# Head attention: three of four reciprocals of the softmax sums go from VectorE to GpSimd, as powers of -1

## The chip, the cores and the metric

The kernel runs on the 8 cores of one Trainium2 chip, one sequence of the batch per core, with no exchange between cores. The metric is the device time of the slowest core in microseconds (us). Every core has TensorE (PE, matrix multiplications), VectorE (DVE), ScalarE (ACT), GpSimd (POOL) and SyncE (SP, which issues the DMAs). Each engine takes its own instructions in order, and semaphores order the engines against each other.

## What is computed

A decoder of two layers on x of shape (8, 256, 512). Six stages follow each other, each of them `x = x + stage(layernorm(x))`: causal attention, a feature attention against a context, a feed-forward network in 8-bit floats, full attention, the "head" attention against the same context, and a mixture of experts. The change lies in the fifth:

```
def _L1_xattn_ref(q, k, v):
    N_HEAD = 8
    b, d, m = q.shape
    ...
    qk = jnp.einsum('bdm,bdn->bmn', qh, kh) * scale
    sm = jax.nn.softmax(qk, axis=-1)
    ret = jnp.einsum('bmn,bcn->bcm', sm, vh)
    return ret.reshape(b, c, m)
...
x = x + _L1_xattn_ref(_layernorm(x, axis=-1), ctx_2048, ctx_2048)
x = x + _L1_ffn_ref(_layernorm(x, axis=-1), L1_ffn_gate_w, ...)
```

A core has 8 heads of 32 rows each, 512 queries (the columns of x) and 512 keys. The softmax is not normalised before it is multiplied by the values: the kernel forms a numerator (values times exponentials) and a denominator (the sum of the exponentials, in every row of the head), and then divides the one by the other.

## The kernel before

The order of every engine in every stage is a list of short tokens, written by hand (PLANS). Nothing is moved by a scheduler. The head stage works in four **parts** (the "query quarters"): part v is tile u = v // 2 of x (128 rows, four heads) and half v % 2 of its columns (256 queries). Per part:

- `s` on PE (four tokens, two products each, L1346) forms scores by query in three banks that are used in turn, and `s` on DVE (L1444, eight per part) takes the maximum of each. A product that refills a bank waits for the maximum three places ahead of it (`ha_free`).
- `g` on DVE (L1454, L1456) writes the negated maxima as a pair of bf16 numbers, `r` on PE (L1356) turns them into a row, and `r` on ACT (L1410) copies it.
- `t` on PE (two tokens, L1370 and L1375) forms the scores by key, less the maximum. `t` on ACT (L1417) takes the exponentials.
- `n` on PE (two tokens, L1390) forms the numerator and the denominator in one bank. `D` on ACT (L1424) copies both, 512 columns, to `taken`, which has two buffers. The copy for part v waits for the quotient of part v - 2 (`h_quot`).
- `q` on DVE (`quotient`) takes the reciprocal of the 256 columns of sums (L1463), multiplies the numerator by it (L1465) and adds the product to x (L1467).

The parts overlap. PE's order at the place of the change is `n10 s30 r2 t20 s31 n11 s32 t21 s33 n20 r3 t30 n21 t31 n30 n31`, DVE's is `g2 q0 s300 ... s331 g3 q1 N0 X0 q2 q3 N1`. `N0` and `N1` are the statistics of the next layer norm for tiles 0 and 1 (L569, L571, L573). GpSimd turns a variance into 1 / sqrt by a power of -0.5 on one column (L585, `norm_pool`), and `X0` on DVE (L578) applies it to tile 0. The experts stage begins on PE with the transposes `T0` and `T1` of the two tiles (L624), and the fillers L607 between them only keep PE busy.

GpSimd has one order for the whole program. Its part here is `N4 N5 G L270`: the two powers for the norm ahead of the head stage, the two for the norm ahead of the experts, a memset, and then a weight conversion (L463), which subtracts in four pieces.

```
        v.wait_ge(s.h_taken, part + 1)
        nc.vector.reciprocal(h.rden, h.taken[:, part % 2, S:2 * S]).then_inc(s.h_rden, 1)
        v.wait_ge(s.h_rden, part + 1)
        nc.vector.tensor_tensor(h.quot, h.taken[:, part % 2, 0:S], h.rden, ALU.mult).then_inc(s.h_quot, 1)
```

`rden` and `quot` have one buffer each.

Of the kernel before, what the change touches and what calls it, by code (L numbers as in the profile page):

```python
# [15 lines left out]
P = 128  # L16
# [3 lines left out]
S = 256  # L20
NT = S // P
HD = 32
G = 4
# [19 lines left out]
ALU = mybir.AluOpType  # L43
ACT = mybir.ActivationFunctionType
AX = mybir.AxisListType
F32 = mybir.dt.float32
# [15 lines left out]


POOL_PIECES = 4


NORM = {"attn0": 0, "feature": 1, "mlp": 2, "attn1": 3, "head": 4, "experts": 5}
# [120 lines left out]
    "program": {  # L188
        "Pool": """
I M K N0 L011 L001 L020 L021 y0 C0 L031 C1 B0 L030 S N1 N2 L120 L141 L130 N3 y3 L140 L121 L131 L160 L151 B1 L150  # L190
L161 N4 N5 G L270 L271 L280 L281
""".split(),
    },
}
# [2 lines left out]
def order(phase, engine):  # L197
    return PLANS[phase][engine]


class Memory:


    def __init__(self, nc, ctx):
        def sb(name, shape, dt):
            return ctx.enter_context(nc.sbuf_tensor("sb_" + name, shape, dt))

        self.x = sb("x", [P, NT, H], F32)
        self.y = sb("y", [P, NT, H], F32)
        self.yhi_reg = sb("yhi_reg", [P, NT * H], BF16)  # L210
        self.ylo_reg = sb("ylo_reg", [P, NT * H], BF16)
        self.c_hi = sb("c_hi", [P, NT, H], BF16)
        self.c_lo = sb("c_lo", [P, NT, H], BF16)
        self.ct = sb("ct", [P, KC, S], F32)
        self.heads_hi = sb("heads_hi", [P, KC, S], BF16)
        self.heads_lo = sb("heads_lo", [P, KC, S], BF16)
        self.wreg = sb("wreg", [P, 2 * KC * 4 * H], BF16)
        self.freg = sb("freg", [P, 2 * 2 * STAGE_W], BF16)
        self.stage = sb("stage", [P, SLOTS, STAGE_W], F32)
        self.split = sb("split", [P, 4, KC, S], BF16)  # L220
        self.work = sb("work", [P, 8192], F32)
        self.bias_o = sb("bias_o", [P, 2, H], F32)
        self.bias_qkv = sb("bias_qkv", [P, 2, 3 * KC], F32)
        self.ident = sb("ident", [P, P], F32)
        self.ident16 = sb("ident16", [P, P], BF16)
        self.mask_qk = sb("mask_qk", [P, 2, P], BF16)
        self.mask_kq = sb("mask_kq", [P, 2, P], BF16)
        self.ones = sb("ones", [P, HD], F32)
        self.ones16 = sb("ones16", [P, P], BF16)
        self.negpad = sb("negpad", [P, 2, NT, G, HD], BF16)  # L230
        self.negrow = sb("negrow", [P, 2, S], BF16)
        self.selreg = sb("selreg", [P, 2 * P], BF16)
        self.context = sb("context", [P, NT, H], F32)
        self.gw16 = sb("gw16", [P, 2, KC, E], BF16)
        self.lane = sb("lane", [P, E], F32)
        self.gate_w = sb("gate_w", [P, KC, E], F32)
        self.bn = sb("bn", [P, NT, 6], F32)
        self.mv = sb("mv", [P, NT, 2], F32)
        self.neghalf = sb("neghalf", [P, NT], F32)
        self.var = sb("var", [P, NT], F32)  # L240
        self.rstd = sb("rstd", [P, NT], F32)
        self.rowmax = sb("rowmax", [P, 2, 8], F32)
        self.negmax = sb("negmax", [P, 2, 8, 2], BF16)
        self.small = sb("small", [P, 64], F32)
        self.banks = [ctx.enter_context(nc.psum_tensor(f"bank{i}", [P, H], F32)) for i in range(8)]

        n = 4 * KC * H
        self.w_hi = self.wreg[:, 0:n].rearrange("p (w c n) -> p w c n", w=4, c=KC)
        self.w_lo = self.wreg[:, n:2 * n].rearrange("p (w c n) -> p w c n", w=4, c=KC)
        n = 2 * KC * H  # L250
        self.qk_hi, self.qk_lo = (self.wreg[:, at:at + n].rearrange("p (w h c n) -> p w h c n", w=2, h=2, c=KC)
                                  for at in (0, 2 * n))
        f8 = self.freg[:, :].bitcast(FP8)
        self.mlp8 = f8
        self.w_gate = f8[:, 0:KC * 2 * HID].rearrange("p (c n) -> p c n", c=KC)
        self.w_down = f8[:, KC * 2 * HID:].rearrange("p (j n) -> p j n", j=HJ)

        self.yt_hi = self.yhi_reg[:, :].rearrange("p (c n) -> p c n", c=KC)
        self.yt_lo = self.ylo_reg[:, :].rearrange("p (c n) -> p c n", c=KC)
        self.y_hi = self.yhi_reg[:, :].rearrange("p (i n) -> p i n", i=NT)  # L260
        self.y_lo = self.ylo_reg[:, :].rearrange("p (i n) -> p i n", i=NT)

        ring = [self.freg[:, k * 2 * STAGE_W:(k + 1) * 2 * STAGE_W] for k in range(2)]
        ring += [self.wreg[:, k * 2 * STAGE_W:(k + 1) * 2 * STAGE_W] for k in range(2)]
        self.ring_hi = [r[:, 0:STAGE_W] for r in ring]
        self.ring_lo = [r[:, STAGE_W:2 * STAGE_W] for r in ring]
# [244 lines left out]
def identity_pool(pool, nc, m, s):  # L511

    nc.gpsimd.memset(m.ident[:, :], 0.0).then_inc(s.zeroed, 1)
    nc.gpsimd.memset(m.neghalf[:, :], -0.5).then_inc(s.zeroed, 1)
    pool.wait_ge(s.zeroed, 2)
    nc.gpsimd.affine_select(out=m.ident[:, :], in_=m.ident[:, :], compare_op=ALU.not_equal, fill=1.0, base=0,
                            pattern=[[-1, P]], channel_multiplier=1).then_inc(s.zeroed, 1)
    pool.wait_ge(s.zeroed, 3)
    nc.gpsimd.tensor_copy(m.ident16[:, :], m.ident[:, :]).then_inc(s.constants, 1)
# [62 lines left out]
def norm_pool(pool, nc, m, s, norm):  # L582
    for i in range(NT):
        pool.wait_ge(s.bn_done, BN_STEPS * (NT * norm + i + 1))
        nc.gpsimd.tensor_tensor(m.rstd[:, i:i + 1], m.var[:, i:i + 1], m.neghalf[:, i:i + 1], ALU.pow)\  # L585
          .then_inc(s.rstd_ready, 1)


def hold_pool(pool, nc, m, s, norm):
# [844 lines left out]
def head_vector(v, nc, m, s):  # L1434
    h = HeadAttention(m)

    def lower(i):
        v.wait_ge(s.hy_hi, i + 1)
        nc.vector.tensor_tensor(m.y_lo[:, i, :], m.y[:, i, :], m.y_hi[:, i, :], ALU.subtract).then_inc(s.hy_lo, 1)

    def maximum(part, n, j):
        at = 8 * part + 2 * n + j
        v.wait_ge(s.ha_full, at + 1)
        nc.vector.tensor_reduce(m.rowmax[:, part % 2, at % 8:at % 8 + 1], h.A[at % 3][:, :], AX.X, ALU.max)\  # L1444
          .then_inc(s.ha_free, 1)

    def negate(part):
        b = part % 2
        v.wait_ge(s.ha_free, 8 * part + 8)
        if part >= 2:  # L1450

            v.wait_ge(s.h_mrow, part - 1)
        top = m.rowmax[:, b, :].rearrange("p (t r) -> p t r", t=NT)
        nc.vector.tensor_scalar(m.negpad[:, b, :, :, 0], top, -1.0, None, ALU.mult).then_inc(s.h_half_max, 1)  # L1454
        v.wait_ge(s.h_half_max, part + 1)
        nc.vector.scalar_tensor_tensor(out=m.negpad[:, b, :, :, 1], in0=top, scalar=-1.0, in1=m.negpad[:, b, :, :, 0],  # L1456
                                       op0=ALU.mult, op1=ALU.subtract).then_inc(s.h_negmax, 1)

    def quotient(part):
        u, half = h.tile_and_half(part)  # L1460
        cols = slice(half * S, (half + 1) * S)
        v.wait_ge(s.h_taken, part + 1)
        nc.vector.reciprocal(h.rden, h.taken[:, part % 2, S:2 * S]).then_inc(s.h_rden, 1)  # L1463
        v.wait_ge(s.h_rden, part + 1)
        nc.vector.tensor_tensor(h.quot, h.taken[:, part % 2, 0:S], h.rden, ALU.mult).then_inc(s.h_quot, 1)  # L1465
        v.wait_ge(s.h_quot, part + 1)
        ins = nc.vector.tensor_tensor(m.x[:, u, cols], m.x[:, u, cols], h.quot, ALU.add)  # L1467
        if half:
            ins.then_inc(s.x_done, 1)

    steps = {"s": maximum, "g": negate, "y": lower, "q": quotient, **norm_steps(v, nc, m, s, h.norm)}
    for item in order("head", "DVE"):
        if item[0] == "L":
            convert_vector(v, nc, m, s, item)
        else:
            steps[item[0]](*numbers(item))
# [278 lines left out]
def program(nc, dram, out):  # L1755
    with ExitStack() as ctx:
        m, s = Memory(nc, ctx), Signals(nc, ctx)
        with nc.Block() as block:
# [23 lines left out]
            @block.gpsimd  # L1782
            def _(pool):
                steps = {
                    "I": identity_pool, "M": masks_pool, "K": ones_pool, "S": selection_pool,
                    "N": norm_pool, "y": hold_pool, "B": bias_pool, "C": context_pool,
                }
                for item in order("program", "Pool"):
                    if item[0] == "L":
                        convert_pool(pool, nc, m, s, item)  # L1790
                    elif item == "G":
                        comb_pool(nc, m, s)
                    else:
                        steps[item[0]](pool, nc, m, s, *numbers(item))
# [85 lines left out]
```

## Time and profile before

| | us |
|---|---|
| median of 3 runs (lowest, highest) | 349.6 (348.55, 350.66) |
| the profiled execution | 348.33 |
| its span on the slowest core, core 4 | 346.6 |
| spans of the 8 cores | 340.4 to 346.6 |
| head stage on core 4, from the first scores to the last copy of sums | 181.7 to 224.4 |
| busy in the span: PE, DVE, ACT, POOL | 298.5, 217.1, 184.5, 78.5 |

The profile is of one execution, and its times count from the first instruction of the core. The span is 1.7 us less than the time of that execution. PE has work for 86% of the span, but fillers are in it. GpSimd runs three instructions of 0.8 us or less between 179 and 229 us, besides a memset.

### The profile page before, as it was taken

Reading aid. Unit: us, or ns where it says so; the run is one execution under the profiler, and the core shown is the slowest. Engines: PE = TensorE matmul, PEld = TensorE weight load, DVE = VectorE, ACT = ScalarE, POOL = GpSimd, SP = SyncE. Lnnn points to the kernel's source line nnn. Section 1 sums busy time; section 2 is a strip of 40 time slices with the busy share of each in tenths; the row PEclk is TensorE's granted clock in tenths of the full one; section 3 lists DMA queues with packets and bytes.
Section 4 is the critical chain, followed back from the end, with each engine's and each line's share of the span. In section 5 each row is a group of like instructions: output and inputs, shape, how many; then the busy total and the mean of one; then the engine's idle time right before and its main releaser. Section 6 shows DMA issues by size and latency. Waiting matters only on the chain.

```text
span 346.6 us, 7684 instructions; the slowest of 8 cores (340.4 to 346.6 us)
## 1 busy us (share of the span) xinstructions
PE 298.5 (86%) x3192; PEld 201.9 (58%) x3192; DVE 217.1 (63%) x402; ACT 184.5 (53%) x282; POOL 78.5 (23%) x125
## 2 busy tenths in 40 slices
PE   2688878799985895977889999979999999999996
PEld 2466444545872584544465544569666767867782
DVE  3437547765389535256878677584776778763463
ACT  2447777747697633445524676631556645645420
POOL 5154920101200672393010000000000000037500
PEclk9999999999998999898999999999999999999999
DMA  7978859513970006808100000007265474700001
GB/s 190 293 249 233 315 162 306 217 48 119 282 269 0 0 9 243 298 2 296 72 2 0 4 2 2 2 2 275 91 213 191 145 268 167 293 2 0 3 0 61
DMA packets 10130, 46.14 MB, mean 133 GB/s; under 512 B 1376, under 2 KB 1392, under 8 KB 10096
## 3 DMA queue, kind: packets, MB, share of 16 engines
q1 hardware_dynamic: 10096, 45.65, 39.4%
q8 instruction: 25, 0.41, 0.5%
q14 instruction: 9, 0.07, 0.1%
HBM read 45.12 MB, written 0.52 MB: 132 GB/s over the span
## 4 chain that ended last, share of the span: by engine, by line
PE 58%; DVE 20%; ACT 10%; issue 5%; DMA 4%; POOL 2%; SPq 0%; ACTq 0%; DVEq 0%
PE bank L1582 19%; PE bank L1596 10%; PE bank L768 7%; PE bank L1346 3%; PE bank L1390 3%; DVE sb_work L1001 3%; PE bank L776 3%; DMA sb_stage<-attn_w 3%; PE bank L794 2%; PE bank L1370 2%; ACT sb_freg L440 2%; POOL sb_wreg L463 2%; PE bank L860 1%; DVE sb_bn L569 1%; DVE sb_wreg L449 1%
## 5 line engine op out<-in xcount | busy, mean ns | idle before, releaser
L463 POOL TENSOR_TENSOR sb_wreg<-sb_stage,sb_wreg 128x256 bf16<-128x256 f32 (+1 forms) x64 | 44.8, 734 | 127.2 <-ACT sb_wreg L438 126.5
L1582 PE MATMUL bank<-sb_yhi_reg,sb_freg 128*128 128x256 bf16 x256 | 43.6, 273 | 0.7 <-DVE sb_ylo_reg L1667 0.7
L438 ACT CAST sb_wreg<-sb_stage 128x1024 bf16<-128x1024 f32 (+1 forms) x28 | 33.9, 1230 | 8.1 <-PE bank L1596 6.3
L1582 PE MATMUL bank<-sb_ylo_reg,sb_freg 128*128 128x256 bf16 x128 | 34.9, 273 | 0.0
L607 PE MATMUL bank<-sb_ident 128*128 128x128 bf16 x440 | 29.3, 222 | 5.0 <-DVE sb_bn L569 4.7
L1582 PE MATMUL bank<-sb_yhi_reg,sb_wreg 128*128 128x256 bf16 x184 | 31.8, 273 | 1.4 <-DVE sb_work L1726 0.9
L768 PE MATMUL bank<-sb_yhi_reg,sb_wreg 128*128 128x256 bf16 x128 | 27.2, 307 | 6.6 <-DVE sb_wreg L449 1.7
L607 PEld LDWEIGHTS bank<-sb_ident 128*128 128x128 bf16 x440 | 26.1, 99 | 9.9 <-DVE sb_bn L569 5.9
L585 POOL TENSOR_TENSOR sb_rstd<-sb_var,sb_neghalf 128x1 f32<-128x1 f32 x12 | 7.6, 637 | 106.4 <-DVE sb_var L573 106.4
L1582 PEld LDWEIGHTS bank<-sb_yhi_reg,sb_freg 128*128 128x128 bf16 x256 | 25.0, 98 | 4.6 <-DVE sb_ylo_reg L1667 0.9
L449 DVE TENSOR_TENSOR sb_freg<-sb_stage,sb_freg 128x1536 bf16<-128x1536 f32 x12 | 20.9, 1754 | 6.9 <-ACT sb_freg L438 6.9
L1582 PE MATMUL bank<-sb_ylo_reg,sb_wreg 128*128 128x256 bf16 x92 | 25.1, 273 | 0.0
L1444 DVE TENSOR_REDUCE sb_rowmax<-bank 128x1 f32<-128x512 f32 x32 | 20.6, 685 | 7.1 <-PE bank L1346 6.3
L440 ACT ACTIVATE sb_freg<-sb_stage 128x1536 fp8e4<-128x1536 f32 x16 | 22.8, 1479 | 3.0 <-DMA sb_stage<-mlp_w 3.0
L1649 ACT CAST sb_work<-sb_work 128x256 bf16<-128x256 f32 (+1 forms) x28 | 11.1, 403 | 24.6 <-DVE sb_work L1726 21.8
L438 ACT CAST sb_freg<-sb_stage 128x1536 bf16<-128x1536 f32 x16 | 23.0, 1468 | 0.0
L1642 ACT ACTIVATE sb_work<-bank 128x256 f32<-128x256 f32 (+1 forms) x28 | 10.6, 382 | 23.0 <-PE bank L1582 22.9
L1596 PE MATMUL bank<-sb_freg,sb_work 128*128 128x512 bf16 x96 | 21.7, 379 | 0.0
L768 PEld LDWEIGHTS bank<-sb_yhi_reg,sb_wreg 128*128 128x128 bf16 x128 | 14.0, 110 | 12.0 <-issue 6.9
L1582 PEld LDWEIGHTS bank<-sb_yhi_reg,sb_wreg 128*128 128x128 bf16 x184 | 18.0, 98 | 4.6 <-issue 1.1
L449 DVE TENSOR_TENSOR sb_wreg<-sb_stage,sb_wreg 128x1536 bf16<-128x1536 f32 (+1 forms) x12 | 19.9, 1662 | 0.3 <-ACT sb_wreg L438 0.3
L965 DVE SCALAR_TENSOR_TENSOR sb_split<-bank,sb_bias_qkv,sb_split 128x256 bf16<-128x256 f32 x16 | 7.5, 480 | 19.9 <-ACT sb_split L907 19.6
(185 smaller groups left out, 626.4 us busy)
## 6 DMA issues: line engine op xcount, KB each, us to landing
sb_stage<-moe_w SPq DMA_DIRECT2D x28, 768.0 KB, 5.7
sb_stage<-mlp_w SPq DMA_DIRECT2D x16, 768.0 KB, 9.5
sb_stage<-attn_w SPq DMA_DIRECT2D x16, 512.0 KB, 10.8
sb_x<-x SPq DMA_DIRECT2D x2, 256.0 KB, 2.9
sb_bias_o<-attn_bo SPq DMA_DIRECT2D x1, 512.0 KB, 13.5
sb_context<-ctx SPq DMA_DIRECT2D x1, 512.0 KB, 15.3
sb_ct<-ctx_t SPq DMA_DIRECT2D x1, 512.0 KB, 17.0
out<-sb_x SPq DMA_DIRECT2D x2, 256.0 KB, 2.1
```

The lines of the kernel that those rows point to most:

```text
L438: nc.scalar.copy(there[0], whole).then_inc(s.hi[n], 1)
L440: nc.scalar.activation(there[0], whole, ACT.Copy, saturate=False).then_inc(s.lo[n % SLOTS][part], 1)
L449: nc.vector.tensor_tensor(there[1], whole, there[0], ALU.subtract).then_inc(s.lo[n % SLOTS][part], 1)
L463: ins = nc.gpsimd.tensor_tensor(there[1][:, at], whole[:, at], there[0][:, at], ALU.subtract)
L607: nc.tensor.matmul(bank[:, 0:P], m.ident16[:, :], m.ident16[:, :], start=True, stop=True)
L768: ins = nc.tensor.matmul(bank[:, 0:S], stat, mov, start=(c == 0 and n == 0), stop=(c == KC - 1 and n == 2))
L776: ins = nc.tensor.matmul(bank[:, :], stat, mov, start=(c == 0 and n == 0), stop=(c == KC - 1 and n == 2))
L1444: nc.vector.tensor_reduce(m.rowmax[:, part % 2, at % 8:at % 8 + 1], h.A[at % 3][:, :], AX.X, ALU.max)\
L1582: ins = nc.tensor.matmul(bank[t % 2][:, 0:S], w[which][:, c, :], y[:, c, :], start=(c == 0 and k == 0), stop=(c == KC - 1 and k == 2))
L1596: ins = nc.tensor.matmul(x.O[i][:, :], hid[t % 4][units, rows], w3[w][units, :], start=(t == 0 and k == 0), stop=(t == TILES - 1 and k == 2))
L1642: nc.scalar.activation(x.silu[t % 2][units, :], x.H1[t % 2][0:count, 0:S], ACT.Silu).then_inc(s.silu_done, 1)
L1649: nc.scalar.copy(x.h_hi[t % 4][units, :], x.hid[t % 4][units, :]).then_inc(s.hid_hi, 1)
```

## The change

GpSimd's order gets three tokens `q0 q1 q2` between `N4` and `N5`. For each of the parts 0 to 2 it waits for the copied sums (`h_taken`), from part 1 on also for the quotient of the part before (`h_quot`, since `rden` has one buffer), and raises the sums to the power -1 in four instructions of 64 columns each. The exponent is a tile of -1 that is filled once at the start. DVE's `quotient` has a reciprocal only in part 3. In the others it waits for `h_rden`, which the last of the four instructions now signals. DVE's order is unchanged otherwise, as is that of PE, ACT and SP.

```diff
+ROOT_PIECES = 4
...
-L161 N4 N5 G L270 L271 L280 L281
+L161 N4 q0 q1 q2 N5 G L270 L271 L280 L281
...
+        self.negone = sb("negone", [P, S // ROOT_PIECES], F32)
...
     nc.gpsimd.memset(m.neghalf[:, :], -0.5).then_inc(s.zeroed, 1)
+    nc.gpsimd.memset(m.negone[:, :], -1.0)
...
+def inverse_pool(pool, nc, m, s, part):
+
+    h = HeadAttention(m)
+    pool.wait_ge(s.h_taken, part + 1)
+    if part:
+
+        pool.wait_ge(s.h_quot, part)
+    w = S // ROOT_PIECES
+    for k in range(ROOT_PIECES):
+        at = slice(k * w, (k + 1) * w)
+        ins = nc.gpsimd.tensor_tensor(h.rden[:, at], h.taken[:, part % 2, S + k * w:S + (k + 1) * w], m.negone[:, :], ALU.pow)
+    ins.then_inc(s.h_rden, 1)
...
-        v.wait_ge(s.h_taken, part + 1)
-        nc.vector.reciprocal(h.rden, h.taken[:, part % 2, S:2 * S]).then_inc(s.h_rden, 1)
+        if part == 3:
+            v.wait_ge(s.h_taken, part + 1)
+            nc.vector.reciprocal(h.rden, h.taken[:, part % 2, S:2 * S]).then_inc(s.h_rden, 1)
         v.wait_ge(s.h_rden, part + 1)
         nc.vector.tensor_tensor(h.quot, h.taken[:, part % 2, 0:S], h.rden, ALU.mult).then_inc(s.h_quot, 1)
```

GpSimd's order around the head stage, before: the last weight conversion of the stages ahead (L463), then the four powers of the two norms in a row (L585), the memset, and the conversions of the experts stage.

```order
L463 TENSOR_TENSOR sb_freg<-sb_stage,sb_freg 128x384 x4
L585 TENSOR_TENSOR sb_rstd<-sb_var,sb_neghalf 128x1 x4
L1750 MEMSET sb_work 128x256
L463 TENSOR_TENSOR sb_wreg<-sb_stage,sb_wreg 128x384 x8
L463 TENSOR_TENSOR sb_freg<-sb_stage,sb_freg 128x384 x8
```

The same with the change (lines of the changed kernel: L465 is the conversion, L588 the power for a norm, L602 the new power).

```order
L465 TENSOR_TENSOR sb_freg<-sb_stage,sb_freg 128x384 x4
L588 TENSOR_TENSOR sb_rstd<-sb_var,sb_neghalf 128x1 x2
L602 TENSOR_TENSOR sb_split<-sb_split,sb_negone 128x64 x12
L588 TENSOR_TENSOR sb_rstd<-sb_var,sb_neghalf 128x1 x2
L1768 MEMSET sb_work 128x256
L465 TENSOR_TENSOR sb_wreg<-sb_stage,sb_wreg 128x384 x8
L465 TENSOR_TENSOR sb_freg<-sb_stage,sb_freg 128x384 x8
```

The twelve powers of the head stage stand between the powers of the two norms, so that both powers for the experts' norm come behind the last of them.

DVE from the negated maxima of part 3 (`g3`) on, before: `q1`, the statistics `N0`, the norm of tile 0 (`X0`, L578), `q2`, and `q3`.

```order
L1454 TENSOR_SCALAR sb_negpad<-sb_rowmax 128x8
L1456 SCALAR_TENSOR_TENSOR sb_negpad<-sb_rowmax,sb_negpad 128x8
L1463 RECIPROCAL sb_split<-sb_split 128x256
L1465 TENSOR_TENSOR sb_split<-sb_split 128x256
L1467 TENSOR_TENSOR sb_x<-sb_x,sb_split 128x256
L569 BN_STATS sb_bn<-sb_x 128x6
L571 BN_AGGR sb_mv<-sb_bn 128x2
L573 TENSOR_SCALAR sb_var<-sb_mv 128x1
L578 TENSOR_SCALAR sb_y<-sb_x,sb_mv,sb_rstd 128x512
L1463 RECIPROCAL sb_split<-sb_split 128x256
L1465 TENSOR_TENSOR sb_split<-sb_split 128x256
L1467 TENSOR_TENSOR sb_x<-sb_x,sb_split 128x256
```

The same with the change, up to the reciprocal of `q3`.

```order
L1471 TENSOR_SCALAR sb_negpad<-sb_rowmax 128x8
L1473 SCALAR_TENSOR_TENSOR sb_negpad<-sb_rowmax,sb_negpad 128x8
L1483 TENSOR_TENSOR sb_split<-sb_split 128x256
L1485 TENSOR_TENSOR sb_x<-sb_x,sb_split 128x256
L572 BN_STATS sb_bn<-sb_x 128x6
L574 BN_AGGR sb_mv<-sb_bn 128x2
L576 TENSOR_SCALAR sb_var<-sb_mv 128x1
L581 TENSOR_SCALAR sb_y<-sb_x,sb_mv,sb_rstd 128x512
L1483 TENSOR_TENSOR sb_split<-sb_split 128x256
L1485 TENSOR_TENSOR sb_x<-sb_x,sb_split 128x256
L1481 RECIPROCAL sb_split<-sb_split 128x256
```

The reciprocals of `q1` and `q2` are gone, and nothing else has moved: the multiplications stand where they stood.

## Rows read from the trace of the kernel before

**Rows 1.** The page: span, and PE's busy time, share, instructions

```profile
span 346.6 us, 7684 instructions; the slowest of 8 cores (340.4 to 346.6 us)
PE 298.5 (86%) x3192; PEld 201.9 (58%) x3192; DVE 217.1 (63%) x402; ACT 184.5 (53%) x282; POOL 78.5 (23%) x125
```

**Rows 2.** The chain that ended last, in order of time: start us, us, what

```profile
206.80 0.83 PE bank L1370 x24
207.85 0.65 PE bank L1346 x6
...
223.85 0.59 ACT sb_split L1424
224.47 1.76 DVE sb_split L1463
```

**Rows 3.** Timeline of DVE, 204 to 225 us: start, duration, instruction, [idle before]

```profile
204.30 1.74 DVE L1463 RECIPROCAL sb_split<-sb_split 128x256 f32<-128x256 f32 x1
206.07 0.42 DVE L1465 TENSOR_TENSOR sb_split<-sb_split 128x256 f32<-128x256 f32 x1
206.53 0.42 DVE L1467 TENSOR_TENSOR sb_x<-sb_x,sb_split 128x256 f32<-128x256 f32 x1
206.88 1.28 DVE L1444 TENSOR_REDUCE sb_rowmax<-bank 128x1 f32<-128x512 f32 x2
...
214.09 0.20 DVE L1456 SCALAR_TENSOR_TENSOR sb_negpad<-sb_rowmax,sb_negpad 128x8 bf16<-128x8 f32 x1
...
218.63 0.55 DVE L578 TENSOR_SCALAR sb_y<-sb_x,sb_mv,sb_rstd 128x512 f32<-128x512 f32 x1 [0.67 <-POOL sb_rstd L585]
219.10 1.75 DVE L1463 RECIPROCAL sb_split<-sb_split 128x256 f32<-128x256 f32 x1
...
224.47 1.75 DVE L1463 RECIPROCAL sb_split<-sb_split 128x256 f32<-128x256 f32 x1 [2.71 <-ACT sb_split L1424]
```

**Rows 4.** Timeline of ACT: the copies of the sums of parts 0 to 3

```profile
201.94 0.59 ACT L1424 COPY sb_split<-bank 128x512 f32<-128x512 f32 x1 [0.54 <-PE bank L1390]
...
210.43 0.59 ACT L1424 COPY sb_split<-bank 128x512 f32<-128x512 f32 x1 [0.43 <-PE bank L1390]
...
218.32 0.62 ACT L1424 COPY sb_split<-bank 128x512 f32<-128x512 f32 x1
...
223.85 0.59 ACT L1424 COPY sb_split<-bank 128x512 f32<-128x512 f32 x1 [2.05 <-PE bank L1390]
```

**Rows 5.** Timeline of PE: `s31` and `r3`, and `T0` of the experts stage

```profile
207.69 0.38 PE L1346 MATMUL bank<-sb_c_hi,sb_yhi_reg 32*128 32x512 bf16 x2
...
214.51 0.29 PE L1356 MATMUL bank<-sb_ident,sb_negpad 128*128 128x128 bf16 x2
...
223.72 0.66 PE L624 MATMUL bank<-sb_ident,sb_y 128*128 128x128 f32 x4
```

**Rows 6.** GpSimd's powers: all of L585 (min/median/max ns), and a pair back to back

```profile
L585 POOL TENSOR_TENSOR sb_rstd<-sb_var,sb_neghalf x12: 544/554/787, 4.9 to 228.4; 128x1 f32<-128x1 f32 x12
...
121.87 1.16 POOL L585 TENSOR_TENSOR sb_rstd<-sb_var,sb_neghalf 128x1 f32<-128x1 f32 x2
```

**Rows 7.** GpSimd's subtractions: of 256 or 384 columns, and of 512 (min/median/max ns)

```profile
L463 POOL TENSOR_TENSOR sb_wreg<-sb_stage,sb_wreg x64: 664/672/1167, 15.7 to 315.3; 128x256 bf16<-128x256 f32 x56, 128x384 bf16<-128x384 f32 x8
...
L1065 POOL TENSOR_TENSOR sb_c_lo<-sb_context,sb_c_hi x2: 1155/1158/1161, 34.8 to 38.4; 128x512 bf16<-128x512 f32 x2
```

**Rows 8.** Timeline of DVE and of GpSimd, 308 to 313 us

```profile
309.99 0.42 DVE L1726 TENSOR_TENSOR sb_work<-sb_work,bank 128x256 f32<-128x256 f32 x1
310.33 2.52 DVE L1732 TENSOR_TENSOR sb_work<-sb_work 128x256 bf16<-128x256 f32 x3
...
308.51 3.72 POOL L463 TENSOR_TENSOR sb_wreg<-sb_stage,sb_wreg 128x384 bf16<-128x384 f32 x4 [79.35 <-ACT sb_wreg L438]
```

**Rows 9.** Stretch 105 to 110 us (PEclk after POOL), and PE's timeline behind its idle time

```profile
105.00:110.00 5.00, 1.95 (x5) 0.72 (x6) 4.97 (x11) 3.72 (x4) 0.00 (x0) 0.78 0.00 0
...
108.06 5.14 PE L1210 MATMUL bank<-sb_freg,sb_heads_hi 128*128 128x512 fp8e4 x16 [3.80 <-ACT sb_heads_hi L1244]
113.17 3.69 PE L1210 MATMUL bank<-sb_freg,sb_heads_lo 128*128 128x512 fp8e4 x16
```

More of the change, by code:

```diff
@@ L1785, in _ @@
                     "I": identity_pool, "M": masks_pool, "K": ones_pool, "S": selection_pool,
-                    "N": norm_pool, "y": hold_pool, "B": bias_pool, "C": context_pool,
+                    "N": norm_pool, "y": hold_pool, "B": bias_pool, "C": context_pool, "q": inverse_pool,
                 }
```

## Prediction, made before the changed kernel ran

> **What bounds the kernel now.** I read the page first [rows 1]: PE is busy for 86% of the span, so it is the first suspect everywhere. Then the chain that ended last, at the head stage [rows 2]: until part 3's sums are copied it runs almost wholly over PE (24 products of `t20`, then `s31`, and so on), and none of the first three reciprocals is on it. Only the fourth is: copy at 223.85, reciprocal at 224.47, 1.76 us. The change leaves that one where it is. Then DVE's timeline [rows 3] and ACT's [rows 4], to see how much room each removed reciprocal has, and GpSimd's rows [rows 6, 7], to price what takes its place. The profiled execution took 348.33 us, the median is 349.6. I add to 348.33 and carry the 1.3 us between the two over to the result.
>
> **What is removed.** Three reciprocals of 1.75 us on DVE, at 204.30, after 214.09 and at 219.10 [rows 3]. The first ends at 206.05. Its multiplication, its addition and the maxima of `s300` follow at 206.07, 206.53 and 206.88. What waits for those maxima is `s31` on PE, at 207.69 [rows 5]. But `t20` stands ahead of it on PE, from 206.80 to 207.63 by the chain [rows 2], so earlier maxima would start `s31` hardly 0.1 us sooner. Behind the third, DVE sits idle for 2.71 us ahead of the fourth [rows 3]. So the removal is worth about **0**, whatever GpSimd does.
>
> **What is added: the price of a step.** Twelve powers of 128x64. The trace has powers of one column only: 0.545 us at the least, and two back to back in 1.16 us, so they don't overlap [rows 6]. For the width there are GpSimd's subtractions [rows 7]: 256 columns 0.664 us, 512 columns 1.155 us, so 1.92 ns a column and 0.17 us fixed. Subtractions and powers are the two bounds of a column:
> - at the least a further column costs what one of a subtraction does: 0.545 + 63 x 0.0019 = 0.67 us a step, 2.7 us for the four steps of a part;
> - at the most all that a one-column power takes above a one-column subtraction (0.545 - 0.17 = 0.375 us) is paid again in every column: 0.545 + 63 x 0.375 = 24.2 us a step, 97 us a part.
>
> The ends lie a factor of 195 apart in the price of a column. A power is many operations where a subtraction is one, and the 0.375 us for one column says that it is so here. But some of that is surely start, and work on consecutive columns may overlap. I take about a tenth of it, **0.035 us** a column, an estimate somewhat above the geometric middle of the ends (0.027), since the nearest row is the power's own. A step is then 0.545 + 63 x 0.035 = 2.75 us, and a part **D = 11.0 us**.
>
> **Where D lies.** GpSimd can start when ACT's copy ends [rows 4]: 202.53 in part 0. Part by part, in the times of before:
> - *q0.* DVE reaches `q0` at 204.30. It takes its instructions in order, so behind the wait stand `s300` to `s331`, `g3` and all the rest, and PE waits for those maxima at `s31`. The power may end at 206.05 without harm, so D = 3.5 is free. With D = 11.0 it ends at 213.5: **+7.5 us**, and PE stands idle for about as long. `n11`, and with it the copy of part 1's sums, is behind `s31` on PE, so it comes later by as much.
> - *clock.* After PE was idle for 3.80 us elsewhere, the same 16 products took 5.14 us instead of 3.69, with a granted clock of 0.78 over the stretch of 5 us that holds the idle time and the restart [rows 9]. A stall like that costs PE **1.45 us** on top. PE is on the path here, so I add it once: the copy of part 1 then ends at 211.02 + 8.95 = 219.97.
> - *q1.* The power of part 1 runs from 219.97 to 230.97. Then DVE multiplies (0.42), and only then may GpSimd overwrite `rden`: it goes on at 231.42. The copy of part 2 ends by then, 218.94 + 8.95 = 227.9, or up to one step later (below).
> - *q2.* From 231.42 to 242.42. Now the order of GpSimd bites: the powers for the norm ahead of the experts stand behind this. So `X0` on DVE, at 218.63 before, waits for 242.42 + 0.55, and starts at 243.05. It takes 0.55, the multiplication and the addition of `q2` 0.88, and the reciprocal of `q3` starts at 244.5. It was at 224.47 [rows 3]: **+20.0 us**. From there the old chain runs on unchanged. The start of PE's `T0` (223.72, [rows 5]) goes to about 243.6, by the same 20 us. The fillers behind it give PE some 8 us to get its clock back, so I take 0 for a second fall, and 1.5 at most.
>
> For D above about 7 us the sum is 3 D - 12.9, for less it is (D - 3.5) for q0 plus (D - 3.5) for q2, 2 D - 7. The one memset of 128x64 at the start is hidden: PE's first work waits for DVE until 6.5 us. No DMA is moved, and SP and ACT keep their orders.
>
> **The port.** Three DVE instructions with two SBUF inputs took 2.52 us instead of 3 x 0.42 while GpSimd subtracted in pieces of 0.9 us, whereas one with a PSUM input took its 0.42 [rows 8]. In the head stage L1456 in `g3` (214.09, [rows 3]) has two SBUF inputs and falls into the power of part 1. `r3` on PE at 214.51 [rows 5] waits for it. So it can be held for up to one step: 2.75 us in my case, which GpSimd's own chain hides, but up to 1.1 us where D is small and nothing else hides it. The Trainium skill's "SBUF — State Buffer", section "Who interferes with whom", says that such a DVE instruction and a GpSimd one that reads SBUF exclude each other for a whole instruction. By that rule the small-D case below is up to a step dearer than its sum, and the trace's 2.52 us agrees.
>
> Sum: 348.33 + 20.0 = 368.4, and with the 1.3 us of the median about **370 us**.
>
> **Rivals.**
> - *The power is hidden: no change.* It decides at D = 3.5 us, 0.88 us a step, 5 ns a column. For it: GpSimd is idle there, and by its rows a plain operation of 256 columns takes 0.66 us [rows 7] where DVE's multiplication takes 0.42 [rows 3], a factor of 1.6. If that held for a reciprocal as well, 1.75 us would become 2.8 us, and nothing would wait: 349.6 us. Against it: the factor is of operations that do one thing per column, and a power of one column alone takes 3 times a subtraction's 0.17. A measurement of this kernel tells about 0.5% from no change, 1.75 us, so the case reaches to 2 D - 7 = 1.75, D = 4.4, 9 ns a column. The Trainium skill's "GPSIMD Engine Reference", section "Engine selection", puts elementwise work on GpSimd at about twice VectorE's time. By that rule D would be 3.5 us, just hidden, and the subtractions here agree with its direction at 1.6; no row of this trace has a power of more than one column.
> - *A little slower.* D from 4.4 to about 6 (up to 15 ns a column): 2 D - 7 gives 1.75 to 5 us, and the port up to a step more. 351.4 to 355 us.
> - *Every column pays in full.* 0.375 us a column, D = 97: 3 x 97 - 12.9 = 278 us, so 628 us. For it: if the cores finish one column before they start the next, this is just what the one-column row says. Against it: then 64 columns would cost 100 times what 64 of a subtraction do.
> - *Faster.* What could bring time is `s31` starting on earlier maxima, if the power ends ahead of 206.05. At D = 2.7 it ends at 205.23, the maxima come 0.8 us sooner, and PE is at `t20` until 207.63 in any case. That gives under 0.1 us, and would have to be 1.75 to count: 349.5 us. I see no wait of DVE on the chain that the three removed instructions feed.
>
> **How the numbers follow.** The price of a column decides alone. Chances: faster by over 0.5% 0.02; hidden, within 0.5%, 0.14; 351.4 to 355 us 0.10; my forecast's own neighbourhood, 355 to 400 us (15 to 75 ns a column, D up to 21), 0.38; 400 to 500 us (to 0.21 us a column, D = 54) 0.18; above that, the columns that pay in full or nearly so, 0.18. The range from 349 to 500 us leaves out the last and the first, 0.20. It is wide because the two bounds of the column are. Slower by over 0.5%: 0.84.
>
> **What will show it.** L602 in the changed profile: twelve powers at 2.75 us each, against 0.67 to 1.1 if hidden and 24 if paid in full. PE idle ahead of L1363, the changed kernel's line of `s31`'s products (L1346 before plus 17), for some 7 us, with the maxima as releaser, and a fallen clock behind it. DVE idle ahead of L1483 three times, released by GpSimd, and ahead of L581 (`X0`) for long. The reciprocal of `q3` no longer behind the copy of the sums but right behind the addition of `q2`. The head stage longer by 20 us, and everything ahead of 202 us and behind `q3` as long as before. I am wrong if the powers take another time (then 3 D - 12.9 or 2 D - 7 should still hold), or if DVE's waits for GpSimd turn out shorter than the four steps, which would say that I misread who waits.

## The result, and the profile after

| | before | after |
|---|---|---|
| median, us | 349.12 (348.55 to 350.66) | 465.71 (464.47 to 466.43) |
| ratio (95% interval) | | 1.3295 (1.3251 to 1.334) |
| profiled execution, us | 348.33 | 465.85 |
| span of the slowest core | 346.6 (core 4) | 464.1 (core 5) |

The change costs 33%, 116.6 us by the medians. The ratios here and below compare only executions in which no core ran at a disturbed clock, so they are not exactly the quotients of the medians. The page of the changed kernel, beside [rows 1]:

```profile
span 464.1 us, 7696 instructions; the slowest of 8 cores (456.4 to 464.1 us)
...
PE 305.1 (66%) x3192; PEld 205.6 (44%) x3192; DVE 211.9 (46%) x399; ACT 184.6 (40%) x282; POOL 205.1 (44%) x138
...
PEclk9999999997999999996556965555569999999999
...
POOL sb_split L602 27%; PE bank L1600 14%; PE bank L1614 7%; PE bank L785 5%; DMA sb_stage<-attn_w 2%; PE bank L793 2%; PE bank L624 2%; PE bank L1227 2%; PE bank L1363 2%; DVE sb_work L1018 2%; PE bank L1407 2%; PE bank L877 2%; PE bank L811 1%; DVE sb_bn L572 1%; ACT sb_freg L442 1%
...
L602 POOL TENSOR_TENSOR sb_split<-sb_split,sb_negone 128x64 f32<-128x64 f32 x12 | 126.4, 10558 | 30.1 <-ACT sb_split L1441 29.5
```

DVE did lose its 5.2 us, and GpSimd gained 126.6: twelve powers of 10.56 us each on average. They now make up 27% of the chain that ended last. One part's reciprocal took 1.75 us on DVE and takes 42.1 us on GpSimd, 24 times as much. PE's granted clock is at half in seven of the forty slices, and at 0.6 in four more.

The timelines of the changed kernel on its slowest core, GpSimd and then DVE, beside [rows 3]. Core 5 here is 1.37 us later than core 4 before by the time that part 0's sums are copied.

```profile
203.98 42.09 POOL L602 TENSOR_TENSOR sb_split<-sb_split,sb_negone 128x64 f32<-128x64 f32 x4 [22.17 <-ACT sb_split L1441]
253.40 42.07 POOL L602 TENSOR_TENSOR sb_split<-sb_split,sb_negone 128x64 f32<-128x64 f32 x4 [7.33 <-ACT sb_split L1441]
296.08 42.25 POOL L602 TENSOR_TENSOR sb_split<-sb_split,sb_negone 128x64 f32<-128x64 f32 x4 [0.60 <-DVE sb_split L1483]
338.30 0.55 POOL L588 TENSOR_TENSOR sb_rstd<-sb_var,sb_neghalf 128x1 f32<-128x1 f32 x1
```

```profile
246.10 0.43 DVE L1483 TENSOR_TENSOR sb_split<-sb_split 128x256 f32<-128x256 f32 x1 [40.33 <-POOL sb_split L602]
...
256.54 0.20 DVE L1473 SCALAR_TENSOR_TENSOR sb_negpad<-sb_rowmax,sb_negpad 128x8 bf16<-128x8 f32 x1
295.51 0.43 DVE L1483 TENSOR_TENSOR sb_split<-sb_split 128x256 f32<-128x256 f32 x1 [38.77 <-POOL sb_split L602]
...
338.88 0.54 DVE L581 TENSOR_SCALAR sb_y<-sb_x,sb_mv,sb_rstd 128x512 f32<-128x512 f32 x1 [41.35 <-POOL sb_rstd L588]
...
340.13 1.75 DVE L1481 RECIPROCAL sb_split<-sb_split 128x256 f32<-128x256 f32 x1
```

DVE waits 40.3, 38.8 and 41.4 us, and each wait ends on GpSimd. The third is not a wait for the power itself but for the norm's power behind it. The last reciprocal starts right behind `q2`, at 340.13.

PE's timeline at the end of the first stall, with `s31` and `n11`, and two stretches, one around the end of this stall and one behind the last (the granted clock stands behind the five busy times):

```profile
247.64 0.60 PE L1363 MATMUL bank<-sb_c_hi,sb_yhi_reg 32*128 32x512 bf16 x1 [38.21 <-DVE sb_rowmax L1461]
...
251.59 1.08 PE L1407 MATMUL bank<-sb_work,sb_ones 128*32 128x256 f32 x8
...
253.21 0.28 PE L1387 MATMUL bank<-sb_yhi_reg,sb_c_lo 32*128 32x256 bf16 x2
...
245.00:250.00 5.00, 2.36 (x17) 0.79 (x21) 3.33 (x6) 0.00 (x0) 1.07 (x1) 0.50 0.00 0
...
340.00:345.00 5.00, 5.00 (x47) 4.94 (x46) 4.75 (x9) 0.59 (x1) 0.82 (x2) 0.50 0.00 0
```

After 38 us without work, eight of the n products take 1.08 us, where before the stall they took 0.61. The granted clock is 0.50, the lower of its two levels, 1.2 GHz. Between the end of part 0's inverse and the copy of part 1's sums lie 7.3 us (246.07 to 253.33), and 5.0 us before (206.05 to 211.02): this stall costs 2.3 us of clock. Behind the last stall the clock is at 0.50 once more.

The 117.5 us between the two spans, put together: 1.37 us that core 5 is later from the start; 114.3 us up to the start of the last reciprocal (340.13 against 224.47, less the 1.37); 0.8 us from there to the first product of the experts (348.04 against 231.60); 1.1 us behind it. Sum 117.6, which is 117.5 and rounding. The 0.8 us are the fallen clock behind the last stall: the fillers ahead of `T1` took 5.74 us at it (L624, 340.45 to 346.19), and `T1`, ready at 345.15, started at 346.02. The 1.1 us are something else: from 348.04 to 355 us the granted clock was back at 1.00. It was 0.86 from 355 to 360 us and 0.97 from 400 to 430, with PE busy all the while, where the kernel before had 1.00. On cores 0 to 3 the experts stage took as long as before within 0.2 us, on cores 4 to 7 it took 0.9 to 1.3 us longer. Why is open; the stall is the same on all eight cores.

### The profile page after: what moved, and what is told of

Read it like the earlier page. It is cut to its first block, busy times and chain, and to the rows that moved or that the text cites. A ratio compares the mean times of both kernels' runs of the same rounds, so it can differ in the third digit from the quotient of the medians.

```text
span 464.1 us, 7696 instructions; the slowest of 8 cores (456.4 to 464.1 us)
## 1 busy us (share of the span) xinstructions
PE 305.1 (66%) x3192; PEld 205.6 (44%) x3192; DVE 211.9 (46%) x399; ACT 184.6 (40%) x282; POOL 205.1 (44%) x138
## 4 chain that ended last, share of the span: by engine, by line
PE 45%; POOL 28%; DVE 14%; ACT 6%; DMA 3%; issue 3%; SPq 0%; DVEq 0%; ACTq 0%; POOLq 0%
POOL sb_split L602 27%; PE bank L1600 14%; PE bank L1614 7%; PE bank L785 5%; DMA sb_stage<-attn_w 2%; PE bank L793 2%; PE bank L624 2%; PE bank L1227 2%; PE bank L1363 2%; DVE sb_work L1018 2%; PE bank L1407 2%; PE bank L877 2%; PE bank L811 1%; DVE sb_bn L572 1%; ACT sb_freg L442 1%
## 5 line engine op out<-in xcount | busy, mean ns | idle before, releaser
L602 POOL TENSOR_TENSOR sb_split<-sb_split,sb_negone 128x64 f32<-128x64 f32 x12 | 126.4, 10558 | 30.1 <-ACT sb_split L1441 29.5
L465 POOL TENSOR_TENSOR sb_wreg<-sb_stage,sb_wreg 128x256 bf16<-128x256 f32 (+1 forms) x64 | 44.7, 732 | 129.4 <-ACT sb_wreg L440 128.7
L641 PE MATMUL bank<-sb_ident,sb_y 128*128 128x128 f32 x32 | 6.0, 334 | 82.0 <-DVE sb_y L581 82.0
L641 PEld LDWEIGHTS bank<-sb_ident,sb_y 128*128 128x128 f32 x32 | 4.3, 169 | 83.1 <-issue 82.3
L1483 DVE TENSOR_TENSOR sb_split<-sb_split 128x256 f32<-128x256 f32 x4 | 1.7, 423 | 79.1 <-POOL sb_split L602 79.1
L588 POOL TENSOR_TENSOR sb_rstd<-sb_var,sb_neghalf 128x1 f32<-128x1 f32 x12 | 7.8, 650 | 66.8 <-DVE sb_var L576 66.8
L1363 PE MATMUL bank<-sb_c_hi,sb_yhi_reg 32*128 32x512 bf16 x32 | 8.2, 398 | 39.3 <-DVE sb_rowmax L1461 39.0
L624 PE MATMUL bank<-sb_ident 128*128 128x128 bf16 x440 | 31.3, 233 | 2.9 <-DVE sb_bn L572 2.8
L1600 PE MATMUL bank<-sb_yhi_reg,sb_wreg 128*128 128x256 bf16 x184 | 31.8, 273 | 1.1 <-DVE sb_work L1744 0.9
L624 PEld LDWEIGHTS bank<-sb_ident 128*128 128x128 bf16 x440 | 28.7, 105 | 7.5 <-DVE sb_bn L572 3.8
L1441 ACT COPY sb_split<-bank 128x512 f32<-128x512 f32 x4 | 2.4, 595 | 73.7 <-PE bank L1407 41.9
L785 PE MATMUL bank<-sb_yhi_reg,sb_wreg 128*128 128x256 bf16 x128 | 25.5, 294 | 6.8 <-DVE sb_wreg L451 1.7
L581 DVE TENSOR_SCALAR sb_y<-sb_x,sb_mv,sb_rstd 128x512 f32<-128x512 f32 x12 | 6.5, 543 | 43.6 <-POOL sb_rstd L588 43.6
## 6 DMA issues: line engine op xcount, KB each, us to landing
sb_stage<-attn_w SPq DMA_DIRECT2D x16, 512.0 KB, 10.9
```

Of the source, the lines that this page charges most:

```text
L465: ins = nc.gpsimd.tensor_tensor(there[1][:, at], whole[:, at], there[0][:, at], ALU.subtract)
L602: ins = nc.gpsimd.tensor_tensor(h.rden[:, at], h.taken[:, part % 2, S + k * w:S + (k + 1) * w], m.negone[:, :], ALU.pow)
L624: nc.tensor.matmul(bank[:, 0:P], m.ident16[:, :], m.ident16[:, :], start=True, stop=True)
L641: ins = nc.tensor.transpose(bank[:, c * P:(c + 1) * P], m.y[:, i, c * P:(c + 1) * P], m.ident[:, :])
L785: ins = nc.tensor.matmul(bank[:, 0:S], stat, mov, start=(c == 0 and n == 0), stop=(c == KC - 1 and n == 2))
L1363: ins = nc.tensor.matmul(h.A[(at + j) % 3][:, :], y[a][r, u, rows_m], c[b][r, u, :], start=(k == 0), stop=(k == 2))
```

## The experiments

The first theory after the result: nothing but the price of a column of the power is different from what was predicted. It was 0.035 us, and (10.54 - 0.545) / 63 = 0.159 us now. The rivals: the hand-over between engines costs by itself; the instruction has a large price whatever its width; the exponent -1 or these numbers are dear; the sum over the three parts came out by chance.

**The waits without the power.** Subtractions in place of the powers, all else as in the changed kernel.

```diff
-        ins = nc.gpsimd.tensor_tensor(h.rden[:, at], h.taken[:, part % 2, S + k * w:S + (k + 1) * w], m.negone[:, :], ALU.pow)
+        ins = nc.gpsimd.tensor_tensor(h.rden[:, at], h.taken[:, part % 2, S + k * w:S + (k + 1) * w], m.negone[:, :], ALU.subtract)
```

> The changed kernel with its twelve powers turned into subtractions of the same 128x64 tiles, with the same waits and the same order (the head attention's sums are then not inverted; this is left wrong). Theory (the price of a column of the power is all of the loss): a step is 0.3 us, four of them are done long before VectorE asks, and removing the reciprocals brings nothing: 349 us, within 0.5% of the kernel before. Rival (the hand-over between the engines, and the norm's power that now stands behind q2, cost by themselves): some us above, 352 to 355 us.

Its profiled execution took 349.01 us. The other times of both kernels scattered too much for a ratio, so the same kernel was measured with more executions.

> The kernel with subtractions in place of the powers once more (sums not inverted, left wrong), in more rounds. The waits that the change adds are in it, and so is the new place of the norm's power. Theory (they cost nothing, and the three removed reciprocals bring nothing): ratio to the kernel before within 0.5% of 1. Rival (a hidden cost of 3 us, which the power's price would have covered): ratio 1.009.

Median 349.13 us, ratio 0.9998 (0.9961 to 1.0036). A subtraction step took 0.320 us. The view of the line in this run:

```profile
L602 POOL TENSOR_TENSOR sb_split<-sb_split,sb_negone x12: 316/320/326, 202.4 to 219.7; 128x64 f32<-128x64 f32 x12
```

So the waits, the hand-over, the norm's power behind `q2` and the three reciprocals fewer on DVE together change nothing that can be measured. That it is not a cost and a gain that cancel is seen in DVE's timeline: the last reciprocal still sits behind 2.42 us of idle time that ends with ScalarE's copy (2.71 before), so neither reaches the chain.

```profile
224.27 1.75 DVE L1481 RECIPROCAL sb_split<-sb_split 128x256 f32<-128x256 f32 x1 [2.42 <-ACT sb_split L1441]
```

All of the 33% is the power's duration and what it sets off.

**One part at a time.** In each of three kernels only one of `q0`, `q1`, `q2` is on GpSimd; DVE keeps the other reciprocals. For part 0:

```diff
-L161 N4 q0 q1 q2 N5 G L270 L271 L280 L281
+L161 N4 q0 N5 G L270 L271 L280 L281
...
-        if part == 3:
+        if part != 0:
```

> Only part 0's inverse on GpSimd, the others on VectorE as before. Theory (GpSimd's 42.1 us against 3.5 us of room, and a slower clock after the stall): 42.1 - 3.5 = 38.6, and 2.3 us for the clock: 41 us above the kernel before, 390 us. Rival (the three parts cost only together, since GpSimd falls behind): 349 to 360 us.

> Only part 1's inverse on GpSimd. Here the room is larger: VectorE reaches q1 3.2 us after the sums are copied and needed its reciprocal until 215.93, 4.9 us after the copy, and 2.7 us of idle time stand behind q2. Theory: 42.1 - 4.9 - 2.7 = 34.5 us, and 1 to 2 us for the clock: 385 us. Rival (every part costs its 42.1 us in full, less what q0 has): 390 us.

> Only part 2's inverse on GpSimd, with the norm's power behind it. Theory: the norm of tile 0 waits for the power, 218.96 + 42.1 + 0.6 = 261.7, then 0.55 and 0.88 us until the last reciprocal, 38.7 us later than before, and 1 to 2 us for the clock: 389 us. Rival (q2 is off the path, since PE has its transposes only after the last sums): under 385 us.

Measured, in us: 389.93, ratio 1.1152 (1.0962 to 1.1341); 383.46, ratio 1.0967 (1.0778 to 1.1155); 389.33, ratio 1.1135 (1.0921 to 1.1348). The theory had 390, 385 and 389. The intervals are wide, but each median is within 2 us of its sum, and the three increases over 349.12 make 40.8 + 34.3 + 40.2 = 115.3 us, against 116.6 for all together. So the rival of the first of these runs, that the parts cost only together, has fallen. The second's rival of 390 us lies just outside its interval, which ends at 389.4. The third's rival, under 385 us, lies partly inside its interval, and there the trace decides: with only part 2 on GpSimd the norm of tile 0 waits for the norm's power behind the powers of `q2`.

```profile
264.19 0.55 DVE L581 TENSOR_SCALAR sb_y<-sb_x,sb_mv,sb_rstd 128x512 f32<-128x512 f32 x1 [43.70 <-POOL sb_rstd L588]
```

DVE's timeline with only part 1 on GpSimd shows the larger room:

```profile
253.58 0.42 DVE L1483 TENSOR_TENSOR sb_split<-sb_split 128x256 f32<-128x256 f32 x1 [38.93 <-POOL sb_split L602]
...
258.96 0.42 DVE L1485 TENSOR_TENSOR sb_x<-sb_x,sb_split 128x256 f32<-128x256 f32 x1
259.31 1.74 DVE L1481 RECIPROCAL sb_split<-sb_split 128x256 f32<-128x256 f32 x1
```

The last reciprocal follows without the 2.7 us of idle time that stood ahead of it before [rows 3]: the stall took that up first.

**The price of a power by itself.** Two kernels like the one before, with further powers on GpSimd in the experts stage, where it is idle for 79 us. One varies the width, the other the exponent and the partitions.

```diff
+    for w in (1, 2, 4, 8, 16, 32, 64, 128):
+        nc.gpsimd.tensor_tensor(out[:, at:at + w], x[:, at:at + w], one[:, at:at + w], ALU.pow)
+        at += w
```

> The kernel before, with eight more powers (3.7 to the power -1) on GpSimd in the experts stage, where it is idle for 79 us and nobody waits for it: 1, 2, 4, 8, 16, 32, 64 and 128 columns wide. Theory (each column is paid, 0.159 us, on 0.39 us fixed, from the 10.54 us for 64 columns and the 0.545 for one): 0.55, 0.70, 1.0, 1.7, 2.9, 5.5, 10.5 and 20.7 us. Rival (a wide power has a large fixed cost, or goes in blocks): steps, such as 10 us from some width on. The kernel's time stays at 349 us.

The groups by shape in the stretch where they ran (busy us, mean ns of one):

```profile
L1759 POOL TENSOR_TENSOR sb_probe<-sb_probe 128x128 f32<-128x128 f32 x1 | 21.7, 21746 | 0.0
L1759 POOL TENSOR_TENSOR sb_probe<-sb_probe 128x64 f32<-128x64 f32 x1 | 10.5, 10541 | 0.0
L1759 POOL TENSOR_TENSOR sb_probe<-sb_probe 128x32 f32<-128x32 f32 x1 | 5.4, 5423 | 0.0
L1759 POOL TENSOR_TENSOR sb_probe<-sb_probe 128x8 f32<-128x8 f32 x1 | 3.2, 3199 | 0.0
L1759 POOL TENSOR_TENSOR sb_probe<-sb_probe 128x16 f32<-128x16 f32 x1 | 3.0, 2971 | 0.0
L1759 POOL TENSOR_TENSOR sb_probe<-sb_probe 128x4 f32<-128x4 f32 x1 | 1.0, 1007 | 0.0
L1759 POOL TENSOR_TENSOR sb_probe<-sb_probe 128x1 f32<-128x1 f32 x1 | 0.8, 769 | 0.0
L1759 POOL TENSOR_TENSOR sb_probe<-sb_probe 128x2 f32<-128x2 f32 x1 | 0.7, 697 | 0.0
```

From 2 to 64 columns it is a straight line, (10.541 - 0.697) / 62 = 0.159 us a column and 0.38 us fixed, except at 8, which is 1.5 us above the line. 128 columns are 1.0 us above it, one column 0.2 us. There is no step and no large fixed cost. DVE's weight conversions at the time (the first row has two of them):

```profile
234.90 3.42 DVE L451 TENSOR_TENSOR sb_freg<-sb_stage,sb_freg 128x1536 bf16<-128x1536 f32 x2
...
256.31 1.75 DVE L451 TENSOR_TENSOR sb_wreg<-sb_stage,sb_wreg 128x1536 bf16<-128x1536 f32 x1
257.98 2.02 DVE L451 TENSOR_TENSOR sb_freg<-sb_stage,sb_freg 128x1536 bf16<-128x1536 f32 x1
```

The power of 8 columns began at 234.94 and that of 128 at 256.96, each inside a conversion, and the excess is about the rest of that conversion. The powers of 16 and of 64 columns had whole conversions in their middle and lie on the line. The kernel took 352.04 us in its single timed execution, beside 350.56 for the kernel before, too few to say anything.

> The kernel before, with four more instructions of 64 columns in GpSimd's idle time: 3.7 to the power -0.5 on 128 partitions, 3.7 to the power -1 on 32 partitions, 3.7 to the power 3.7 on 128 partitions, and a multiplication. Theory (a power costs 0.165 us for a column whatever the numbers, and all partitions of a column go together): 10.5, 10.5, 10.5 and 0.3 us. Rival 1 (the exponent -1 or the values of the sums are dear): the first or third far from 10.5. Rival 2 (each partition is worked on by itself): the second at a quarter, 2.7 us, or between.

GpSimd's timeline in that kernel, and below it DVE's at the same time:

```profile
228.98 10.78 POOL L1757 TENSOR_TENSOR sb_probe<-sb_probe 128x64 f32<-128x64 f32 x1
239.72 10.54 POOL L1758 TENSOR_TENSOR sb_probe<-sb_probe 32x64 f32<-32x64 f32 x1
250.24 10.51 POOL L1759 TENSOR_TENSOR sb_probe<-sb_probe 128x64 f32<-128x64 f32 x1
260.73 1.75 POOL L1760 TENSOR_TENSOR sb_probe<-sb_probe 128x64 f32<-128x64 f32 x1
```

```profile
244.26 1.75 DVE L451 TENSOR_TENSOR sb_wreg<-sb_stage,sb_wreg 128x1536 bf16<-128x1536 f32 x1
250.54 1.75 DVE L451 TENSOR_TENSOR sb_wreg<-sb_stage,sb_wreg 128x1536 bf16<-128x1536 f32 x1
```

The exponent -0.5, 32 partitions instead of 128, and 3.7 as the exponent all cost 10.5 to 10.8 us, and the kernel took 348.19 us in its single timed execution. Neither the values tried nor the partitions matter, which takes away both rivals. What I had wrong is the last row: the multiplication took 1.75 us and not 0.3. A conversion on DVE ran from 260.54 for 1.76 us, and GpSimd's instruction, which began 0.2 us behind it, lasted until 0.2 us past its end. The other way round there was no wait: the conversions at 244.26 and 250.54 took their usual 1.75 us in the middle of powers.

**One instruction for a part.** `ROOT_PIECES = 1` in the changed kernel.

```diff
-ROOT_PIECES = 4
+ROOT_PIECES = 1
```

> The changed kernel with one power of 256 columns for each part, in place of four of 64. Theory (the column is what costs): 0.39 + 256 x 0.159 = 41.1 us in place of 42.1, so 3 x 1 us less: 463 us. Rival (the instruction is what costs, 10.5 us each): 10.5 us a part, 3 x 10.5 - 12.9 = 19 us above the kernel before, 368 us.

461.43 us, ratio 1.3156 (1.3093 to 1.3219), and one power of 256 columns takes 41.26 us by the median. The intervals of this ratio and the changed kernel's don't overlap. By the medians the cut into four costs 4 us of 116.6, the columns the rest. The powers themselves explain 2.5 of these 4 us (three times 42.1 less 41.26). The rival, 368 us, has fallen.

**The predicted price, made real.** If only the price of a column was wrong, then a power with as few columns as fit the predicted step must give the predicted time.

```diff
-        at = slice(k * w, (k + 1) * w)
-        ins = nc.gpsimd.tensor_tensor(h.rden[:, at], h.taken[:, part % 2, S + k * w:S + (k + 1) * w], m.negone[:, :], ALU.pow)
+        at = slice(k * w, k * w + 15)
+        ins = nc.gpsimd.tensor_tensor(h.rden[:, at], h.taken[:, part % 2, S + k * w:S + k * w + 15], m.negone[:, 0:15], ALU.pow)
```

> The changed kernel, but each of the twelve powers does only the first 15 of its 64 columns, so that a step has the price of the prediction: 0.39 + 15 x 0.157 = 2.75 us, 11.0 us a part (the other columns are not inverted and left wrong). Theory (only the price of a column was misjudged; the sum 3 D - 12.9 holds, and the clock and the tail cost 0 to 3 us more): 369 to 372 us. Rival (the sum was right at 42 us a part by chance): outside 365 to 376 us.

> The same with 8 of the 64 columns (the others not inverted, left wrong): a step 0.39 + 8 x 0.157 = 1.65 us, 6.6 us a part, where the prediction's other sum holds, 2 D - 7 = 6.2 us, and a shorter stall of TensorE. Theory: 355 to 357 us. Rival (the port: VectorE's instruction in g3 is held for a step, as the prediction said at most): 1.6 us more, 357 to 358.5 us. Rival (any wait on GpSimd's power costs its whole time): 3 x 6.6 = 20 us, 369 us.

With 15 columns the steps took 2.742 us by the median, four of them 10.9 us, and the kernel 371.39 us, ratio 1.0594 (1.0538 to 1.0649), which is 369.9 us on 349.12. The prediction said 370 for a part of 11.0 us. With 8 columns a part took 6.4 to 6.5 us, and the kernel 359.21 us, ratio 1.0257 (1.0203 to 1.0311), 358.1 us: above what I had expected of it, and the trace says why.

```profile
212.96 0.60 PE L1363 MATMUL bank<-sb_c_hi,sb_yhi_reg 32*128 32x512 bf16 x1 [2.60 <-DVE sb_rowmax L1461]
...
212.00:218.00 6.00, 5.04 (x41) 1.75 (x43) 2.79 (x5) 0.30 (x1) 0.00 (x0) 0.57 0.00 0
...
218.72 6.44 POOL L602 TENSOR_TENSOR sb_split<-sb_split,sb_negone 128x8 f32<-128x8 f32 x4 [7.33 <-ACT sb_split L1441]
...
222.40 0.20 DVE L1473 SCALAR_TENSOR_TENSOR sb_negpad<-sb_rowmax,sb_negpad 128x8 bf16<-128x8 f32 x1
...
230.00:236.00 6.00, 2.96 (x47) 1.98 (x48) 1.68 (x4) 2.39 (x4) 4.25 (x4) 1.00 0.00 0
```

These are rows of PE, of the stretch from 212 to 218 us (the granted clock is 0.57), of GpSimd, of DVE, and of a later stretch in the kernel with 8 columns. PE sat idle for only 2.60 us, and yet it paid the same 2.3 us of clock as after 38 us: part 0's inverse ends at 211.39 and part 1's copy at 218.65, 7.3 us again and not 5.0. The copy of part 2 then comes 8.6 us behind that of part 1, and 7.9 before, so the clock costs 0.65 us more there, which a longer power would hide. The length of the idle time alone does not decide this: PE was idle again for 2.92 us, until 234.97, and the granted clock from 230 to 236 us is 1.00. What does decide stays open. The time of 358.1 us by itself would fit the rival of the port, 357 to 358.5, but the port is not it: L1473 took its 0.20 us in the middle of the power of part 1. So 3.0 for `q0`, 2.3 and 0.65 for the clock and 2.8 for `q2` (the part after its copy) make 8.8 of the 9.0 us.

**A version of the stage's end.** What is left on the chain is ScalarE's copy of part 3's sums and the last reciprocal. This kernel is the one before, with DVE reading the bank itself in part 3. ScalarE's order loses its last copy, `D3`.

```diff
...
-        v.wait_ge(s.h_taken, part + 1)
-        nc.vector.reciprocal(h.rden, h.taken[:, part % 2, S:2 * S]).then_inc(s.h_rden, 1)
+        last = part == 3
+        taken = h.sums if last else h.taken[:, part % 2]
+        v.wait_ge(*((s.h_sums, 8) if last else (s.h_taken, part + 1)))
+        nc.vector.reciprocal(h.rden, taken[:, S:2 * S]).then_inc(s.h_rden, 1)
         v.wait_ge(s.h_rden, part + 1)
-        nc.vector.tensor_tensor(h.quot, h.taken[:, part % 2, 0:S], h.rden, ALU.mult).then_inc(s.h_quot, 1)
+        nc.vector.tensor_tensor(h.quot, taken[:, 0:S], h.rden, ALU.mult).then_inc(s.h_quot, 1)
```

> The kernel before, with part 3's quotient read straight from the bank, without ScalarE's copy ahead of it. The only reciprocal on the chain is part 3's, and the copy of 0.59 us ahead of it is on the chain too. Theory (only what stands between the last sums and the last norm counts in this stage): 0.6 us faster, less what reading the bank costs: 348.5 us, ratio 0.998. Rival (something else ends last there): 349.1 us.

348.64 us, ratio 0.9973 (0.9943 to 1.0004). DVE's timeline in it:

```profile
225.80 1.76 DVE L1465 RECIPROCAL sb_split<-bank 128x256 f32<-128x256 f32 x1 [2.09 <-PE bank L1390]
227.59 0.42 DVE L1467 TENSOR_TENSOR sb_split<-bank,sb_split 128x256 f32<-128x256 f32 x1
```

The reciprocal now begins when PE is done, and reading the bank costs nothing more: 1.76 and 0.42 us, where from SBUF it was 1.75 and 0.42. The idle time ahead of it is 2.09 us in place of 2.71, the 0.6 us that the theory had. Whether the kernel is faster by that much stays open, since the interval holds 1.

## Why the prediction was right about the direction and far off in size

The forecast was 370 us. Measured were 465.71, inside the range of 349 to 500, in the case that the prediction called 400 to 500 us and gave 0.18. The predicted increase was 20 us, the measured one 116.6.

- **What bounds the kernel, and what is removed.** Right. With subtractions in place of the powers the kernel took 0.9998 (0.9961 to 1.0036) of the time before, and the last reciprocal still waited for ScalarE's copy.
- **The price of a step: this is the term that failed.** The prediction took "about a tenth" of the 0.375 us that a one-column power took above a subtraction, 0.035 us a column, from ends that lay a factor of 195 apart. It is 0.159 us, 42% of that excess. A step was 10.54 us and not 2.75, D 42.1 us and not 11.0. Both ends held, but the choice between them leaned on a middle that nothing in the trace supported. The fixed part was right: 0.545 us for a first column. In the rival that every column pays in full, "100 times" should be about 80: 24.2 us against the 0.29 that its own rows give for a subtraction of 64 columns.
- **The form of the sum.** Right for a long power: 3 x 42.1 - 12.9 = 113.4 us, against 114.3 in the trace up to the last reciprocal. With a step of 2.74 us the kernel ran in 369.9 us by its ratio. The parts alone came out at 389.93, 383.46 and 389.33 us where their sums had 390, 385 and 389. For a short power the prediction had 2 D - 7, with the clock at nothing and no reason given. With D = 6.4 that is 5.8 us, and the kernel with 8 columns took 9.0 more, 3.0 of them for the clock.
- **The clock.** Right in kind, too small: 1.45 us was taken from the one idle time of the trace, and it was 2.3. For a second fall the prediction took 0, with 1.5 at most, and it cost 0.8. The two make 1.7 of the 3.2 us between 113.4 and 116.6. Another 1.1 lie in the experts stage of the profiled core, at a clock of 1.00 at its start, and their cause is open.
- **The port.** Wrong: "it can be held for up to one step". L1473 took 0.20 us at 256.54, inside the power of part 1 (253.40 to 295.47), as it had taken before [rows 3]. The prediction drew this from subtractions [rows 8], and powers don't behave like them. It was hidden in the forecast and so changed no number. But in the rival "a little slower" it would have added up to a step, and the kernel with 8 columns shows that it adds nothing. The Trainium skill's "SBUF — State Buffer", section "Who interferes with whom", has a DVE instruction with two SBUF inputs and a GpSimd instruction that reads SBUF contend for one lock, which the first holds for its whole length. For a GpSimd instruction that begins inside a DVE conversion the runs agree: it lasted until the conversion was done (1.75 us for a multiplication that began at 260.73). For a DVE instruction inside a power they don't: conversions took 1.75 us in the middle of powers of 10.5 us. Here the measurement decides.
- **The rival of the hidden power** leaned on a factor of 1.6 between the engines, from a multiplication and a subtraction. For the inverse the factor is 24. The Trainium skill's "GPSIMD Engine Reference", section "Engine selection", has about 2 for adding or multiplying two inputs. The rows of subtraction and multiplication agree in direction, at 1.6 [rows 3, 7]. The inverse as a power does not follow it.

## What to carry to other kernels

Rows of one column did not give the cost of 64 or 256: either measure a second width (one more instruction in an engine's idle time is enough), or keep the whole span between the bounds as the forecast. A removed instruction that nothing on the chain waits for brings nothing, and the wait that replaces it stands ahead of all that its engine does next: 3.5 us of room in an in-order queue turned 42 us into a stall of TensorE. If an engine with idle time is to take over work, compare the duration with the room at that place first.

## What the runs showed of the hardware that I had not expected

- A power on GpSimd costs 0.38 us and 0.159 us a column, by the line through 2 and 64 columns, the same for 32 and 128 partitions, for exponents of -1, -0.5 and 3.7, and for the softmax sums as for a constant. A subtraction costs 1.92 ns a column [rows 7], so the power costs 83 times as much.
- In the middle of a power DVE's two-input instructions keep their time (0.20 and 1.75 us), though they don't beside GpSimd's subtractions [rows 8]. GpSimd's instructions that begin inside a DVE conversion are the slow ones: 1.75 us for a multiplication of 64 columns, 1.5 us too much for 8 columns of power, 1.0 for 128. The one conversion that took 2.02 us came just as this last power had got free of the conversion ahead. So a power seems to need what it shares with DVE at its beginning only; no run tests that by itself.
- TensorE paid 2.3 us of clock after being idle for 2.60 us, no less than after 38.21 us, and nothing after 2.92 us in the same execution, on all eight cores.
